# A two-layer graph network on one core: the gate's bias moved from TensorE to VectorE, the negative branch of the leaky ReLU from VectorE to ScalarE, and a new head

## The chip, the cores and the metric

The kernel runs on one core of one Trainium2 chip. The metric is the device time of one execution in microseconds (us), the median of several runs. A profiled execution adds, for each engine, when each instruction ran and what it waited for. TensorE (PE) multiplies matrices, VectorE (DVE) and ScalarE (ACT) work on tiles element by element and can read and write PSUM, the memory that TensorE writes to. GpSimd (POOL) works on tiles in SBUF. SyncE (SP) issues most of the transfers (DMAs).

## The reference

64 graphs of 128 nodes with 128 features each go through two layers. The adjacency `adj` holds only zeros and ones, so of the first layer's three directions only the one for relation 1 counts.

```python
h = maximum(layernorm(x), 0)
# first layer: hh = h @ W_loop.T ; g = hh @ Wg_loop.T
vals = (hh + b_loop) * sigmoid(g + bg_loop)
x = x + relu((adj == 1).T @ vals)
# second layer: graph attention
f = maximum(layernorm(x), 0)
hw = f @ W_w.T + W_b ; q = hw @ Q_w.T + Q_b ; k = hw @ K_w.T + K_b
e = q @ k.T / sqrt(128)
e = where(e >= 0, e, 0.2 * e)          # the leaky ReLU
e = where(adj == 0, -1e9, e)
x = x + relu(softmax(e) @ hw)
```

## The kernel before, in words

The 64 graphs are cut into 16 groups of 4. A tile of a group is 128x512: 128 nodes by 4 graphs of 128 columns. Everything is in 32-bit floats; one 128x128 product of such floats shows in the trace as two matmuls (x8 for a group of four).

Each engine has a program of its own, a list of calls written out by hand (`tensor_program`, `vector_program`, `scalar_program`, `pool_program`, `sync_program`), and takes its calls strictly in that order. Semaphores say when an input is there or a buffer is free, so a call that has to wait holds up all that stands behind it on its engine. Stages of several groups are mixed in each list: while group g is in its first layer, groups g-1 to g-3 are in the second.

The stages of a group g, with their engines:

- `first_statistics`, `first_deviation` or `both_deviations`, `first_norm_here`: mean and variance on VectorE, the root and the normalization on GpSimd.
- `turn_first` (TensorE, transposes into bank `b_v`), `relu_first` (ScalarE).
- `h_product` (TensorE, into `h_view`, half of the banks `b_hg`) and `gate_arguments` (TensorE, into `g_view`, the other half). Ahead of its four products `gate_arguments` runs one bf16 matmul of 512 columns, `spread` times `parts`, that puts the gate's bias into the bank (three bf16 parts of it, in rows 0, 32 and 64 of `parts`).
- `gate_tanh` (ScalarE, sigmoid by way of tanh), `bias_h` (VectorE, the bias of h), `gated_values` (VectorE).
- `one_hot` (ScalarE), `relational` (TensorE), `residual` (VectorE).
- `second_statistics`, `second_norm`, `turn_second`, `relu_second` in the same way, then `v_product`, `v_to_sbuf`, `hw_product`, `hw_to_sbuf` and `scores` (TensorE, into bank `b_e`). `hw_product` writes into both halves of `b_hg`, so it waits until `gate_tanh` and `bias_h` of an earlier group have read them.
- `take_mask` (VectorE, masks the scores in place), `steep_branch` (VectorE, 128x512, the negative branch of the leaky ReLU into `steep`), `scores_to_logits` (VectorE, four fused sums with a minimum), `exponentials` (ScalarE), `turn_p` (TensorE), `pT_to_sbuf` (ScalarE), `weighted` (TensorE, into `b_pv`), `invert_sums` (VectorE), `attention` (ScalarE), `add_attention` (GpSimd), `store` (SyncE).

The last group (15) runs some of these in halves of two graphs, with `e` of the second half in bank `b_agg`. Its `weighted` waits for `attention` of group 14, which reads the same bank.

Ahead of the groups stands the head: weights are loaded, turned and multiplied (`turn_gate_weights`, `gate_product`, `turn_score_weights`, `query_key_products`, `score_products`), and `fold_gate_rows` and `fold_gate_rest` make `parts` out of bias rows that were loaded three times each.

## Time and profile before

| | |
|---|---|
| median of 3 runs | 147.43 us (147.39 to 147.52) |
| the profiled execution, whole | 147.22 us |
| its span in the trace | 145.4 us |
| busy in the span: TensorE / weight loads | 134.4 / 120.6 us |
| VectorE / GpSimd / ScalarE | 122.2 / 113.0 / 104.8 us |
| granted TensorE clock | 0.995 of full speed |

The span runs from the first to the last event of the trace; 1.8 us of the execution lie around it. An engine's busy time is the union of its instructions' times: instructions overlap a little, so the distance from one start to the next (the pitch), not the duration, is what one more instruction costs a full engine. The profile also gives the chain that ended last, followed back from the end through whatever released each step.

### The profile page before, as it was taken

The page shows a single profiled execution, that of the slowest core. Times are in us where ns is not written, and L with a number is a line of the kernel's source. Part 1 is how long each engine was busy: PE and PEld are TensorE (multiplying, and loading weights), DVE is VectorE, ACT ScalarE, POOL GpSimd, SP SyncE. Part 2 cuts the span into 40 slices and gives each one's busy share as a digit, 9 for nine tenths or more (in the row PEclk, how much of TensorE's full clock was granted, in tenths as well). Part 3 has the DMA queues.
Part 4 walks back from the last instruction along what each step waited for, and adds up shares of the span by engine and source line. Part 5 has one row for each costly group of instructions (what it writes and reads, how often), then busy time and mean ns, then how long its engine had stood idle before and what let it go on. Part 6 is the DMA issues. An engine that isn't in the chain of part 4 may idle for free.

```text
span 145.4 us, 3735 instructions
## 1 busy us (share of the span) xinstructions
PE 134.4 (92%) x1045; PEld 120.6 (83%) x1045; DVE 122.2 (84%) x527; ACT 104.8 (72%) x286; POOL 113.0 (78%) x212
## 2 busy tenths in 40 slices
PE   7699969999999999999999999999999998999830
PEld 2379958989898989989898989898989896989620
DVE  0999988979998989899989999998789697898760
ACT  0556764475695987699789689885698958799910
POOL 8688799995969796999999896989698936763330
PEclk9999999999999999999999999999999999999997
DMA  3798270204220527040555500422002050023143
GB/s 88 214 297 216 77 198 21 72 2 144 77 74 0 144 78 215 0 128 24 144 146 149 147 0 0 137 82 77 0 5 71 3 147 5 0 72 108 51 119 94
DMA packets 26136, 13.17 MB, mean 91 GB/s; under 512 B 889, under 2 KB 26114, under 8 KB 26114
## 3 DMA queue, kind: packets, MB, share of 16 engines
q1 hardware_dynamic: 25830, 12.78, 30.7%
q8 instruction: 9, 0.15, 0.4%
q10 hardware_dynamic: 284, 0.13, 0.3%
q14 instruction: 13, 0.11, 0.2%
HBM read 8.72 MB, written 4.19 MB: 89 GB/s over the span
## 4 chain that ended last, share of the span: by engine, by line
PE 79%; POOL 5%; DVE 5%; issue 3%; DMA 2%; ACT 1%; POOLq 0%; DVEq 0%
PE b_agg L1191 9%; PE b_e L1222 9%; PE b_hg L1209 9%; PE b_turn L1113 9%; PE b_v L1200 9%; PE b_pv L1231 8%; PE b_hg L1168 8%; PE b_hg L1181 8%; PE b_v L1113 5%; DMA pool_of_tiles<-in_x 2%; PE b_hg L1178 2%; POOL pool_of_tiles L400 2%; POOL pool_of_tiles L416 1%; DVE bn L745 1%; PE b_hg L1154 1%
## 5 line engine op out<-in xcount | busy, mean ns | idle before, releaser
L745 DVE BATCH_NORM_STATS2 bn<-pool_of_tiles 128x6 f32<-128x128 f32 x128 | 27.6, 277 | 3.0 <-DMA pool_of_tiles<-in_x 2.6
L409 POOL TENSOR_SCALAR pool_of_tiles<-pool_of_tiles,neg_means,roots 128x128 f32<-128x128 f32 x60 | 28.1, 480 | 1.3
L400 POOL TENSOR_SCALAR pool_of_tiles<-pool_of_tiles,neg_means,roots 128x128 f32<-128x128 f32 x60 | 27.0, 463 | 0.5
L416 POOL TENSOR_TENSOR pool_of_tiles<-att,pool_of_tiles 128x512 f32<-128x512 f32 x15 | 19.0, 1273 | 6.6 <-ACT att L509 6.6
L379 POOL TENSOR_TENSOR roots<-variances,minus_half 128x8 f32<-128x8 f32 x13 | 21.3, 1641 | 0.0
L545 ACT ACTIVATE p<-logits,neg_max 128x128 f32<-128x128 f32 x64 | 20.5, 399 | 0.6 <-DVE neg_max L843 0.6
L1191 PEld LDWEIGHTS b_agg<-vals,onehot 128*128 128x128 f32 x128 | 15.9, 191 | 4.0 <-issue 3.8
L1231 PE MATMUL b_pv<-hW,pT 128*128 128x129 f32 x128 | 17.1, 276 | 1.0 <-ACT att L509 0.7
L509 ACT ACTIVATE att<-b_pv,rinv 128x128 f32<-128x128 f32 x60 | 17.1, 373 | 1.0 <-DVE rinv L865 1.0
L1191 PE MATMUL b_agg<-vals,onehot 128*128 128x128 f32 x128 | 17.1, 277 | 0.6 <-issue 0.6
L1209 PE MATMUL b_hg<-w_hw,pool_of_tiles 128*128 128x130 f32 x128 | 17.2, 276 | 0.0
L1209 PEld LDWEIGHTS b_hg<-w_hw,pool_of_tiles 128*128 128x128 f32 x128 | 15.9, 191 | 1.5 <-issue 1.4
L1231 PEld LDWEIGHTS b_pv<-hW,pT 128*128 128x128 f32 x128 | 15.6, 191 | 1.5 <-DVE pT L883 0.9
L1181 PEld LDWEIGHTS b_hg<-w_hg,pool_of_tiles 128*128 128x128 f32 x120 | 15.8, 192 | 1.2 <-issue 0.7
L1222 PE MATMUL b_e<-pool_of_tiles,vT 128*128 128x128 f32 x124 | 16.5, 275 | 0.0
L1200 PE MATMUL b_v<-pool_of_tiles,w_v 128*128 128x512 f32 (+1 forms) x32 | 16.0, 580 | 0.0
L1168 PE MATMUL b_hg<-w_hg,pool_of_tiles 128*128 128x128 f32 x120 | 15.8, 275 | 0.0
L1181 PE MATMUL b_hg<-w_hg,pool_of_tiles 128*128 128x128 f32 x120 | 15.8, 275 | 0.0
L1222 PEld LDWEIGHTS b_e<-pool_of_tiles,vT 128*128 128x128 f32 x124 | 15.1, 192 | 0.0
L1168 PEld LDWEIGHTS b_hg<-w_hg,pool_of_tiles 128*128 128x128 f32 x120 | 14.7, 192 | 0.5 <-issue 0.5
L843 DVE CUSTOM_DVE_ANT_0 logits<-b_e,steep 128x128 f32<-128x128 f32 x62 | 14.2, 283 | 0.5
L523 ACT ACTIVATE onehot<-adj 128x512 f32<-128x512 int32 x16 | 10.2, 647 | 5.3 <-PE b_agg L1191 5.3
(148 smaller groups left out, 273.8 us busy)
## 6 DMA issues: line engine op xcount, KB each, us to landing
adj<-in_adj SPq DMA_DIRECT2D x16, 256.0 KB, 2.9
pool_of_tiles<-in_x SPq DMA_DIRECT2D x15, 256.0 KB, 2.8
out<-pool_of_tiles SPq DMA_DIRECT2D x15, 256.0 KB, 2.3
out<-pool_of_tiles SPq DMA_DIRECT2D x2, 128.0 KB, 2.8
pool_of_tiles<-in_x ACTq DMA_DIRECT2D x1, 128.0 KB, 2.9
pool_of_tiles<-in_x SPq DMA_DIRECT2D x1, 128.0 KB, 2.6
W_loop<-in_L_gnn_W_loop SPq DMA_DIRECT2D x1, 64.0 KB, 2.1
Wg_loop<-in_L_gnn_Wg_loop SPq DMA_DIRECT2D x1, 64.0 KB, 2.0
```

The lines of the kernel that those rows point to most:

```text
L379: pool.tensor_tensor(roots[r][:, :, :], variances[r][:, :, :], minus_half[:, :].rearrange("p (k b) -> p k b", k=2), ALU.pow).then_inc(S["r ...
L400: ins = pool.tensor_scalar(graph(xn0[r], b), graph(x[g % X_RING], b), neg_means[m][:, 0, b:b + 1], rstd[0][m][:, b:b + 1], ALU.add, ALU.mult)
L409: ins = pool.tensor_scalar(graph(xn1[r], b), graph(x1[g % Y_RING], b), neg_means[r][:, 1, b:b + 1], rstd[1][r][:, b:b + 1], ALU.add, ALU.mult)
L545: ins = nc.scalar.activation(graph(p[r], b), graph(logits[r], b), ACT.Exp, bias=neg_max[r][:, b:b + 1], scale=-1.0)
L745: ins = nc.vector.bn_stats(bn[k][r][:, b, :], graph(tile, b))
L1168: ins = nc.tensor.matmul(h_view[:, b, :], graph(h0T[g % 2], b), w_hg[:, 0:D], start=True, stop=True)
L1181: ins = nc.tensor.matmul(g_view[:, b, :], graph(h0T[g % 2], b), w_hg[:, D:2 * D], start=False, stop=b == PER - 1)
L1191: ins = nc.tensor.matmul(graph(b_agg, b), graph(onehot[g % 2], b), graph(vals[g % 2], b), start=True, stop=True)
L1200: nc.tensor.matmul(out_bank[:, c], w_v[:, :], h1T[g % 2][:, c], start=True, stop=True).then_inc(S["v"], 1)
L1209: ins = nc.tensor.matmul(hg_view[:, b, 0:HW_COLS], graph(h1T[g % 2], b), w_hw[:, :], start=True, stop=True)
L1222: ins = nc.tensor.matmul(graph(e, b), graph(vT[g % 2], b), graph(h1T[g % 2], b), start=g < LAST, stop=g < LAST or b == graphs_of(half)[-1])
L1231: ins = nc.tensor.matmul(pv_view[:, b, 0:D + 1], graph(pT[g % 2], b), hW[g % 2][:, b, 0:D + 1], start=True, stop=True)
```

## The change

It has four parts, and new call orders for all five engines.

- **Gate bias.** The bf16 matmul in `gate_arguments` is gone. After the products VectorE adds the bias to `g_view` in place (`bias_gates`, 128x512), and `gate_tanh` waits for that. Group 0 has `bias_first_gates` (two of 128x2x256).
- **Negative branch.** `steep_branch` is now ScalarE's: four Relu activations of 128x128 per group with scale -0.8 and a bias column each, where VectorE had one 128x512 instruction. In group 15 they are two and two.
- **Head.** Each bias row is loaded once, into one partition, and one matmul (`spread_rows`) spreads them over 128 partitions; `fold_rows` moves them to SBUF. Bias columns are loaded by three DMAs of 128x1 instead of being made by matmuls. The score weights are turned ahead of the gate weights. `parts`, `rest` and their five VectorE instructions are gone, a matmul of 128 columns in `score_products` too, and another is folded into its neighbour.
- **Small ones.** GpSimd no longer makes `neg_means` and subtracts the mean itself. The very last store is issued from ScalarE's queue, the one ahead of it still from SyncE's.

```diff
         def gate_arguments(pe, S, g, vals=0, hwS=0, h_biased=0, tanh=0):
...
-            nc.tensor.matmul(g_view[:, :, :], spread[:, :], parts[:, D:2 * D].unsqueeze(1).to_broadcast([128, PER, D]),
-                             start=True, stop=False)
             for b in range(PER):
-                ins = nc.tensor.matmul(g_view[:, b, :], graph(h0T[g % 2], b), w_hg[:, D:2 * D], start=False, stop=b == PER - 1)
+                ins = nc.tensor.matmul(g_view[:, b, :], graph(h0T[g % 2], b), w_hg[:, D:2 * D], start=True, stop=True)
...
+        def bias_gates(dve, S, g):
+            dve.wait_ge(S["hg"], g + 1)
+            nc.vector.tensor_tensor(g_view[:, :, :], g_view[:, :, :], each_graph(gate_rows[:, D:2 * D]), ALU.add)\
+                .then_inc(S["biased"], 1)
...
         def gate_tanh(act, S, g, half=None):
-            act.wait_ge(S["hg_first" if first else "hg"], g + 1)
+            act.wait_ge(S["biased_first" if first else "biased"], g + 1)
...
-        def steep_branch(dve, S, g):
-            nc.vector.scalar_tensor_tensor(by_graph(steep), by_graph(b_e), SLOPE - 1.0,
-                                           hW[g % 2][:, :, STEEP:STEEP + 1].to_broadcast([128, PER, D]), ALU.mult, ALU.max)\
-                .then_inc(S["steep"], 1)
...
+        def steep_branch(act, S, g, half=None):
+            r = g % 2
+            act.wait_ge(S["hwS"], counted_to(g, half))
...
+            for b in graphs_of(half):
+                ins = nc.scalar.activation(graph(steep, b), graph(e, b), ACT.Relu, scale=SLOPE - 1.0,
+                                           bias=hW[r][:, b, STEEP:STEEP + 1])
+            ins.then_inc(S["steep"], 1)
...
+        def spread_rows(pe):
+            pe.wait_ge(rows_in, 48)
+            nc.tensor.matmul(b_pv[:, 4 * D:7 * D], ones[:, :], bias_row[:, :], start=True, stop=True).then_inc(rows_spread, 1)
...
-            store_last(sp, S, 1)
...
                 scalar_program(act, main)
+                store_last(act, main, 1)
```

TensorE around the gate arguments of group 10, before. The rows are, in order, `turn_second(8)`, `h_product(10)`, the bias matmul, the gate arguments, `scores(7)`, `turn_p(6)` and `hw_product(8)`.

```order
114 L1113 MATMUL b_turn<-ident,pool_of_tiles 128x128 x4
115 L1168 MATMUL b_hg<-w_hg,pool_of_tiles 128x128 x4
116 L1178 MATMUL b_hg<-parts,spread 128x512
117 L1181 MATMUL b_hg<-w_hg,pool_of_tiles 128x128 x4
118 L1222 MATMUL b_e<-pool_of_tiles,vT 128x128 x4
119 L1113 MATMUL b_turn<-ident,p 128x128 x4
120 L1209 MATMUL b_hg<-w_hw,pool_of_tiles 128x130 x4
```

The same engine and group, changed. L1179 is now the gate product, L1168 `h_product`, L1198 `v_product(8)`, L1229 `weighted(6)` and L1207 `hw_product(8)`.

```order
102 L1179 MATMUL b_hg<-w_hg,pool_of_tiles 128x128 x4
103 L1118 MATMUL b_turn<-ident,p 128x128 x4
104 L1168 MATMUL b_hg<-w_hg,pool_of_tiles 128x128 x4
105 L1198 MATMUL b_v<-pool_of_tiles,w_v 128x512
106 L1229 MATMUL b_pv<-hW,pT 128x129 x4
107 L1207 MATMUL b_hg<-w_hw,pool_of_tiles 128x130 x4
```

The bias matmul is gone, and between the gate product and the `hw_product` that needs the gate's bank back stand four other calls, where two stood.

ScalarE near the end, before, from `relu_second(14)` on: `pT_to_sbuf` is L538, `attention` L509, `v_to_sbuf` L517, `exponentials` L545.

```order
142 L502 ACTIVATE pool_of_tiles<-b_turn 128x512
143 L538 ACTIVATE pT<-b_turn 128x512
144 L509 ACTIVATE att<-b_pv,rinv 128x128 x4
145 L517 ACTIVATE vT<-b_v,v_bias 128x512
146 L545 ACTIVATE p<-logits,neg_max 128x128 x4
147 L502 ACTIVATE pool_of_tiles<-b_turn 128x256
148 L509 ACTIVATE att<-b_pv,rinv 128x128 x4
149 L502 ACTIVATE pool_of_tiles<-b_agg 128x256
```

The same engine changed, from `relu_second(14)` (L498) on, up to `steep_branch(14)`.

```order
161 L498 ACTIVATE pool_of_tiles<-b_turn 128x512
162 L505 ACTIVATE att<-b_pv,rinv 128x128 x4
163 L595 ACTIVATE steep<-b_e,hW 128x128 x4
164 L534 ACTIVATE pT<-b_turn 128x512
165 L513 ACTIVATE vT<-b_v,v_bias 128x512
166 L541 ACTIVATE p<-logits,neg_max 128x128 x4
167 L498 ACTIVATE pool_of_tiles<-b_turn 128x256
168 L505 ACTIVATE att<-b_pv,rinv 128x128 x4
169 L498 ACTIVATE pool_of_tiles<-b_agg 128x256
170 L595 ACTIVATE steep<-b_e,hW 128x128 x4
```

Two `steep_branch` calls of four activations have come in; two more half calls, of group 15, follow further on, ahead of the last exponentials.

## Rows read from the trace of the kernel before

**Rows 1.** Busy time by stretch: stretch, its length, then each engine's busy us (x instructions)

```profile
5.00:30.00 25.00, 22.73 (x171) 19.91 (x170) 22.82 (x101) 14.25 (x44) 21.64 (x43) 1.00 0.53 149
30.00:120.00 90.00, 90.00 (x732) 83.67 (x731) 80.38 (x342) 72.20 (x191) 76.54 (x135) 1.00 0.28 80
120.00:137.60 17.60, 16.55 (x126) 14.44 (x125) 14.96 (x71) 16.03 (x49) 10.07 (x14) 1.00 0.15 46
```

**Rows 2.** The chain that ended last: start, length, engine, what

```profile
75.28 0.89 PE b_pv L1231 x8
...
79.25 0.22 PE b_hg L1178
79.47 0.89 PE b_hg L1181 x8
80.36 0.89 PE b_e L1222 x8
...
81.69 0.90 PE b_hg L1209 x8
...
83.02 0.89 PE b_pv L1231 x8
...
120.94 0.60 issue
```

**Rows 3.** Groups of instructions by line: busy us, mean ns

```profile
L834 DVE SCALAR_TENSOR_TENSOR steep<-b_e,hW 128x512 f32<-128x512 f32 x15 | 10.2, 682 | 0.3
L828 DVE TENSOR_TENSOR b_e<-b_e,masked 128x512 f32<-128x512 f32 x15 | 10.3, 689 | 1.4 <-PE b_e L1222 1.4
L1269 PE MATMUL b_pv<-bias_row,ones 1*128 1x128 f32 x2 | 0.5, 321 | 0.0
L1267 PE MATMUL b_pv<-c_col,A 128*128 128x1 f32 x2 | 0.4, 250 | 0.0
```

**Rows 4.** The head in order of time: start, length, engine, what

```profile
9.33 1.75 POOL L400 TENSOR_SCALAR pool_of_tiles<-pool_of_tiles,neg_means,roots 128x128 f32<-128x128 f32 x4
...
11.74 0.60 PE L1113 MATMUL b_v<-ident,pool_of_tiles 128*128 128x128 f32 x4
...
21.69 0.66 PE L1113 MATMUL b_v<-ident,pool_of_tiles 128*128 128x128 f32 x4 [1.21 <-POOL pool_of_tiles L400]
```

**Rows 5.** ScalarE in order of time, in a full stretch

```profile
62.48 0.69 ACT L517 ACTIVATE vT<-b_v,v_bias 128x512 f32<-128x512 f32 x1
63.06 1.26 ACT L545 ACTIVATE p<-logits,neg_max 128x128 f32<-128x128 f32 x4
64.23 0.57 ACT L502 ACTIVATE pool_of_tiles<-b_turn 128x512 f32<-128x512 f32 x1
64.71 0.58 ACT L555 ACTIVATE th<-b_hg 128x512 f32<-128x512 f32 x1
65.19 1.14 ACT L509 ACTIVATE att<-b_pv,rinv 128x128 f32<-128x128 f32 x4
66.24 0.60 ACT L538 ACTIVATE pT<-b_turn 128x512 f32<-128x512 f32 x1
```

**Rows 6.** The last stretch in order of time, ScalarE, TensorE and VectorE

```profile
125.49 0.60 ACT L502 ACTIVATE pool_of_tiles<-b_turn 128x512 f32<-128x512 f32 x1
...
136.91 0.69 ACT L545 ACTIVATE p<-logits,neg_max 128x128 f32<-128x128 f32 x2 [0.24 <-DVE neg_max L843]
...
137.55 1.14 ACT L509 ACTIVATE att<-b_pv,rinv 128x128 f32<-128x128 f32 x4
...
138.84 1.13 PE L1231 MATMUL b_pv<-hW,pT 128*128 128x129 f32 x8 [0.74 <-ACT att L509]
...
140.64 0.75 DVE L889 TENSOR_TENSOR pool_of_tiles<-att,pool_of_tiles 128x256 f32<-128x256 f32 x2
```

**Rows 7.** The last two stores, by their line: duration min/median/max ns, starts

```profile
L260 SPq DMA_DIRECT2D out<-pool_of_tiles x2: 469/705/941, 141.1 to 142.1; - x2
...
DMA to landing us min/median/max: 2.8/2.8/2.8
```

More of the change, by code:

```diff
@@ L636, in scalar_program @@
             mask(act, S, 4)
+            exponentials(act, S, 3)
+            attention(act, S, 2)
+            steep_branch(act, S, 4)
+            relu_second(act, S, 5)
+            relu_first(act, S, 8)
             mask(act, S, 5)
-            v_to_sbuf(act, S, 4)
-            exponentials(act, S, 3)
-            relu_second(act, S, 5)
+            pT_to_sbuf(act, S, 3)
             gate_tanh(act, S, 7)
-            attention(act, S, 2)
-            pT_to_sbuf(act, S, 3)
-            relu_first(act, S, 8)
@@ L1576, in scalar_again @@
                 nc.scalar.activation(vT[0][:, :], b_v[:, :], ACT.Identity, bias=v_bias[:, 0:1]).then_inc(S["vT"], 1)
+                act.wait_ge(S["scores"], again("scores", g))
+                act.wait_ge(S["hwS"], again("hwS", g))
+                for b in range(PER):
+                    ins = nc.scalar.activation(graph(steep, b), graph(b_e, b), ACT.Relu, scale=SLOPE - 1.0,
+                                               bias=hW[0][:, b, STEEP:STEEP + 1])
+                ins.then_inc(S["steep"], 1)
                 act.wait_ge(S["logits"], again("logits", g, PER, PER))
```

709 lines of the change are left out of this document (343 added, 366 removed), and 1 row of the table NAMES.

## The prediction

> **What bounds the kernel now.** I read the stretches first [rows 1]. The reader is to see that from 30 to 120 us TensorE is busy 90.00 of 90.00 us, while VectorE has 80.38 and ScalarE 72.20; from 120 to 137.6 that turns round, with ScalarE at 16.03 of 17.60 us, TensorE at 16.55, VectorE at 14.96 and GpSimd at 10.07; TensorE's calls there have gaps and ScalarE's hardly, as the fourth view shows. A busy TensorE can still be one that overlaps badly, so I took the chain of waits second [rows 2]: through the whole middle it is nothing but TensorE calls laid end to end, from one `weighted` at 75.28 to the next at 83.02, 7.74 us a group. In this stretch the time is TensorE's list, and what leaves that list leaves the time, as long as the others keep up. In the head, third, the list waits for others: the transposes of group 1 start at 11.74, 0.66 us after GpSimd's norm of that group, which runs from 9.33 to 11.08, and the transposes of group 3 stand 1.21 us for GpSimd [rows 4]. In the tail, fourth, ScalarE runs almost without a gap from `relu_second(14)` at 125.49 to the last exponentials at 136.91 and `attention(14)` at 137.55, for which the last `weighted` waits 0.74 us [rows 6].
>
> **The bias matmul.** In the chain it takes 0.22 us [rows 2], so I take 0.216 us each (the chain shows 0.21 and 0.22); 15 of them make 3.24 us. From `score_products` go a matmul of 128 columns from one partition and one single-column product. The first counts two instructions at a mean of 321 ns that overlap; two matmuls take some 0.42 us of the list; the second, two at 250 ns, some 0.21 [rows 3]. Together 3.24 + 0.42 + 0.21 = 3.87 us, all behind 11.74 us. What goes ahead of that (the bias columns' matmuls, the two bias matmuls of group 0) I cost at nothing: GpSimd's norm of group 1 hides it. That norm needs VectorE's statistics of group 1, which now stand behind both halves of `first_norm(0)` instead of between them. The second half has to wait for GpSimd's second root, so the statistics come some 0.9 us later; GpSimd gets 0.3 back for the `neg_means` it no longer makes, and its norm ends at 11.7 instead of 11.08. So the transposes of group 1 stay at 11.7, now with GpSimd right in front of them. If the norm were not late, the head could give 0.6 us more; if the three column loads or the spread rows come late, up to 1 us less. From there I walked the changed lists to group 2's `relational`: it ends at 22.9 against 24.1 before, where the removed work explains 1.06 and the shorter wait for GpSimd 0.26 (0.95 instead of 1.21).
>
> **VectorE.** It loses `steep_branch`, 682 ns, and gets `bias_gates`, for which the nearest row is the masking of the scores, an add in place in PSUM of the same size, 689 ns [rows 3]. That is nothing per group; VectorE has 80.38 of 90.00 us now and has to do the same in 87.6, 92% instead of 89%. Its price is in the order, below under the second rival. GpSimd gets 0.2 to 0.3 us a group back; it has no part in the sum.
>
> **ScalarE.** It gets four activations of 128x128 a group from PSUM, each with a column operand. The nearest row is `attention`: four of the same size out of PSUM, with a column as scale, pitch 66.24 - 65.19 = 1.05 us for four. The dearer row is the exponentials, which read SBUF with a column as bias: 64.23 - 63.06 = 1.17 us [rows 5]. Not under one full-width pass, 64.71 - 64.23 = 0.48. I take 1.05, since memory and operands are those of `attention`. In the middle, 90 us are 11.6 groups of 7.74, so ScalarE has 72.20 / 11.6 = 6.21 us a group and then 7.26, against TensorE's new 7.74 - 0.22 = 7.52. TensorE still bounds it, with 3% to spare on ScalarE.
> The Trainium skill (ScalarE: Activation LUTs, section What ACT_TABLE_LOAD costs) gives an activation with a column as bias about 280 ns + 0.833 ns per element, less 93 ns of overlap, which for 128 columns is 0.294 us, an estimate of 1.18 us for four. By that the tail below would be 0.4 us longer, and the time 0.4 us later.
>
> **The tail.** TensorE reaches `turn_second(14)` earlier by 3.87 + 0.26, and by 0.60 more because the stop at 120.94 [rows 2] was a wait for the gated values of group 15, which the new order makes ready earlier; but `scores(13)`, 0.89 us, now stands ahead of it. `relu_second(14)` so starts at 125.49 - 3.87 - 0.26 - 0.60 + 0.89 = 121.65. From there ScalarE's list to the end of the last exponentials took 137.60 - 125.49 = 12.1 us before [rows 6]. Now I add up pitches: five full-width calls of `relu_second`, `pT_to_sbuf` and `v_to_sbuf` at 0.48 to 0.58 and four of half width at some 0.35, an estimate from those (3.9 us in all), three `attention` at 1.05 (3.15), three groups of exponentials at 1.17 (3.5) [rows 5], three groups of steep branches at 1.05 (3.15): 13.7 us. Walking the list with its inputs, only `steep_branch(13)` waits, some 0.3 us for the mask behind the statistics of group 15. So 14.1 us, 2.0 more than before; the last exponentials end at 135.75, `attention(14)` follows as before, and the last `weighted` starts at 136.95 instead of 138.84: 1.9 us earlier. This is where half of TensorE's gain is given back.
> The last store. Both were issued from SyncE's queue, and the first holds it for 941 ns, until 142.06; the second lands 2.8 us later [rows 7]. Its data is there at 141.4, when the second add is over [rows 6]. From ScalarE's queue it can go at 141.45: 0.6 us less.
>
> **The sum.** -1.9 - 0.6 = -2.5 us. The walks have no unforeseen wait in them, and the old order too had 1.21 and 0.60 us of those; I keep 0.5 us for them. 147.22 - 2.5 + 0.5 = 145.2 for an execution like the profiled one. The median lies 0.21 us above that execution, so the forecast for the median is 145.4.
>
> **Rivals.**
> *ScalarE becomes the bound in the middle.* For it: 7.26 of 7.52 us, and 7.38 with the dearer pitch, leaves 0.14 to 0.26 us a group for all its waits, where it now stands idle 17.80 of 90 us [rows 1]. Each group's negative branch stands in line between `take_mask` and `scores_to_logits`, two VectorE calls, and a ScalarE call ahead of it may itself wait for a bank. Against it: many of today's waits are only there because ScalarE is early. If each of 11 groups takes 7.75 instead of 7.52, 2.5 us are lost and the time is 147.9, slower than before; it decides from 0.2 us a group on. The Trainium skill (same page, section Rules for kernel authors) says that relu, max, add and mul belong on VectorE and not on ScalarE; by this rule it is this rival that comes out.
> *The bank of the gate is held longer.* Gate product, then VectorE, then tanh, then the bank is free for `hw_product`; it was gate product, tanh. One VectorE pass of 0.69 and one of tanh at 0.58 with the handovers make 1.4 us. The old order left 81.69 - 80.36 = 1.33 us between the two [rows 2], the new one for group 10 leaves four calls, 0.44 + 0.89 + 0.86 + 0.89 = 3.08. So 1.7 us are spare, against a queue on VectorE that may hold four statistics (1.17 us) or a group of logits (0.84) ahead of the add, or both: 2.0. If TensorE waits 0.15 us in each of 13 groups, 2.0 us go and it is 147.4, no change; with 0.3 it is slower.
> *The tail is not ScalarE's.* If the end follows TensorE as the middle does, the gain is 3.87 + 0.26 + 0.60 + 0.6 = 5.3 us, 142.1. For it only that the walk may be too slow; against it 16.03 of 17.60 us busy before 3 us are added. Half way, 143.7, is what I would take for it.
>
> **How the numbers follow.** Forecast as worked out, 0.60, with a range of its own from 144.2 to 146.6; ScalarE as the bound 0.16; the bank 0.14; the tail not ScalarE's 0.10. What a measurement tells from no change is 0.2%, 0.3 us. The first and last count as faster, and of the two others the part with small waits, about a third of the bank's case (0.05) and a fifth of ScalarE's (0.03): faster 0.78. What lies near 147.4 in both is the same, 0.07, and the rest slower, 0.15. The range leaves out the slow ends of the first two rivals and the far end of the third: 143.6 to 147.4.
>
> **What would show it.** Right: TensorE busy without a gap from 30 to some 115 us with 7.52 us a group in the chain; the steep branches at 1.05 us for four; `turn_first(1)` at 11.7; from `relu_second(14)` to the last exponentials 14 us in which ScalarE hardly stops; the last store issued within 0.1 us of its add. Wrong: waits of TensorE for `th` or for VectorE's results spread over the middle; a chain that runs through `steep` there; a head that ends later than 22.9 us with the third `relational`; a tail under 13 us.

## The result, and the profile after

The changed kernel takes 182.11 us (181.89 to 183.81, 4 runs), the kernel before 147.48 us on the same chip: ratio 1.241, interval 1.232 to 1.250. The forecast was 145.4 us, with a range up to 147.4. It was wrong by 37 us, and in sign. The profiled execution took 182.21 us, 180.4 of them in the span.

First the stretches, as in [rows 1]: stretch, its length, busy us of TensorE, weight loads, VectorE, ScalarE and GpSimd, then granted clock, DMA share and GB/s.

```profile
5.00:30.00 25.00, 19.70 (x117) 15.89 (x118) 18.18 (x78) 11.08 (x35) 20.78 (x27) 0.86 0.47 130
30.00:120.00 90.00, 71.83 (x548) 64.04 (x547) 65.55 (x280) 63.82 (x181) 87.43 (x103) 0.98 0.24 69
```

In the middle TensorE went from 90.00 of 90.00 us to 71.83. VectorE and ScalarE, the two engines that the change loads and that both inner rivals were about, are less busy than I counted on, at 65.55 and 63.82, as fewer groups pass in the same time (9.8 us each from group 2 to 15, by the starts of `relational` at 28.57 and 155.39). GpSimd, "no part in the sum", went from 76.54 to 87.43. The chain that ended last says the same, by engine, before and then changed, and so do four groups of the changed kernel:

```profile
PE 79%; POOL 5%; DVE 5%; issue 3%; DMA 2%; ACT 1%; POOLq 0%; DVEq 0%
...
POOL 61%; PE 14%; issue 10%; DVE 7%; ACT 2%; DMA 2%; SPq 1%; POOLq 1%; DVEq 0%; ACTq 0%
...
L405 POOL TENSOR_SCALAR pool_of_tiles<-pool_of_tiles,moments,roots 128x128 f32<-128x128 f32 x60 | 48.7, 823 | 1.1
L396 POOL TENSOR_SCALAR pool_of_tiles<-pool_of_tiles,moments,roots 128x128 f32<-128x128 f32 x60 | 48.9, 827 | 0.5
...
L846 DVE TENSOR_TENSOR b_hg<-b_hg,rows 128x512 f32<-128x512 f32 x15 | 10.4, 692 | 13.7 <-PE b_hg L1179 13.7
L595 ACT ACTIVATE steep<-b_e,hW 128x128 f32<-128x128 f32 x62 | 18.0, 391 | 1.7 <-issue 1.7
```

L405 and L396 are `second_norm` and `first_norm_here`, 823 and 827 ns for one graph. Their rows of before:

```profile
L409 POOL TENSOR_SCALAR pool_of_tiles<-pool_of_tiles,neg_means,roots 128x128 f32<-128x128 f32 x60 | 28.1, 480 | 1.3
L400 POOL TENSOR_SCALAR pool_of_tiles<-pool_of_tiles,neg_means,roots 128x128 f32<-128x128 f32 x60 | 27.0, 463 | 0.5
```

Same shape, same engine, as many instructions; `x + (-mean)` is now written `x - mean`. The two operations that I had argued about came out as costed: the gate's bias 692 ns against the 689 of [rows 3], and four negative branches on ScalarE at a pitch of 1.00 us, against 1.05 taken. Four rows of ScalarE in the tail, to be read beside [rows 6], show it (162.05 - 161.05), and the length of the tail, from `relu_second(14)` at 159.55 to the end of the last exponentials at 173.23, 13.7 us:

```profile
159.55 0.60 ACT L498 ACTIVATE pool_of_tiles<-b_turn 128x512 f32<-128x512 f32 x1 [1.94 <-PE b_turn L1118]
...
161.05 1.17 ACT L595 ACTIVATE steep<-b_e,hW 128x128 f32<-128x128 f32 x4
162.05 0.66 ACT L534 ACTIVATE pT<-b_turn 128x512 f32<-128x512 f32 x1
...
171.78 1.45 ACT L541 ACTIVATE p<-logits,neg_max 128x128 f32<-128x128 f32 x4
```

From the figures of the Trainium skill (ScalarE: Activation LUTs, What ACT_TABLE_LOAD costs) the prediction worked out an estimate of 1.18 for these four; this trace decides for 1.00.

The chain of the changed kernel in the middle, start, length, what, in place of the TensorE calls of [rows 2]:

```profile
39.82 2.35 POOL pool_of_tiles L405 x3
42.17 3.11 POOL pool_of_tiles L396 x4
...
45.37 0.20 POOL variances L373
...
45.65 1.66 POOL roots L376
```

Eight normalizations at 0.78 us are 6.2 us a group, with the root 1.66 and `add_attention` 1.3: 9.2 us of GpSimd against the 7.5 of TensorE's list. The waits from 30 to 150 us name it too (us in total, times, longest):

```profile
PEld b_turn L1118 <- POOL pool_of_tiles L405: 15.9, 9, 3.3
...
PE b_turn L1118 <- POOL pool_of_tiles L405: 13.5, 9, 2.4
...
PE b_v L1118 <- POOL pool_of_tiles L396: 10.1, 9, 2.1
```

### The profile page after: what moved, and what is told of

Same layout as the page of the kernel before. It is cut to its first block, busy times and chain, and to the rows that moved or that the text cites. A ratio compares the mean times of both kernels' runs of the same rounds, so it can differ in the third digit from the quotient of the medians.

```text
span 180.4 us, 3717 instructions
## 1 busy us (share of the span) xinstructions
PE 140.9 (78%) x1017; PEld 120.8 (67%) x1017; DVE 124.2 (69%) x519; ACT 120.0 (66%) x349; POOL 151.7 (84%) x192
## 4 chain that ended last, share of the span: by engine, by line
POOL 61%; PE 14%; issue 10%; DVE 7%; ACT 2%; DMA 2%; SPq 1%; POOLq 1%; DVEq 0%; ACTq 0%
POOL pool_of_tiles L405 23%; POOL pool_of_tiles L396 22%; POOL roots L376 8%; POOL pool_of_tiles L412 6%; DVE bn L777 2%; PE b_hg L1157 2%; PE b_turn L1118 2%; DMA W_wb<-in_L_gnn_W_w 2%; PE b_v L1118 2%; PE b_hg L1168 1%; PE b_hg L1179 1%; PE b_v L1198 1%; POOL variances L373 1%; PE b_e L1220 1%; DVE moments L782 1%
## 5 line engine op out<-in xcount | busy, mean ns | idle before, releaser
L405 POOL TENSOR_SCALAR pool_of_tiles<-pool_of_tiles,moments,roots 128x128 f32<-128x128 f32 x60 | 48.7, 823 | 1.1
L396 POOL TENSOR_SCALAR pool_of_tiles<-pool_of_tiles,moments,roots 128x128 f32<-128x128 f32 x60 | 48.9, 827 | 0.5
L412 POOL TENSOR_TENSOR pool_of_tiles<-att,pool_of_tiles 128x512 f32<-128x512 f32 x15 | 19.6, 1314 | 10.3 <-ACT att L505 10.3
L1118 PE MATMUL b_turn<-ident,pool_of_tiles 128*128 128x128 f32 x64 | 10.8, 291 | 16.6 <-POOL pool_of_tiles L405 16.6
L490 ACT ACTIVATE pool_of_tiles<-b_v 128x512 f32<-128x512 f32 (+1 forms) x16 | 9.3, 582 | 17.3 <-PE b_v L1118 17.2
L498 ACT ACTIVATE pool_of_tiles<-b_turn 128x512 f32<-128x512 f32 (+1 forms) x16 | 9.5, 592 | 17.1 <-PE b_turn L1118 17.1
L1118 PEld LDWEIGHTS b_turn<-ident,pool_of_tiles 128*128 128x128 f32 x64 | 7.0, 142 | 19.7 <-POOL pool_of_tiles L405 19.4
L846 DVE TENSOR_TENSOR b_hg<-b_hg,rows 128x512 f32<-128x512 f32 x15 | 10.4, 692 | 13.7 <-PE b_hg L1179 13.7
L595 ACT ACTIVATE steep<-b_e,hW 128x128 f32<-128x128 f32 x62 | 18.0, 391 | 1.7 <-issue 1.7
L1229 PEld LDWEIGHTS b_pv<-hW,pT 128*128 128x128 f32 x128 | 15.8, 191 | 4.9 <-ACT pT L534 2.6
L1229 PE MATMUL b_pv<-hW,pT 128*128 128x129 f32 x128 | 17.5, 279 | 1.7 <-ACT pT L534 1.0
L1118 PE MATMUL b_v<-ident,pool_of_tiles 128*128 128x128 f32 x62 | 10.1, 284 | 10.9 <-POOL pool_of_tiles L396 10.8
L1207 PE MATMUL b_hg<-w_hw,pool_of_tiles 128*128 128x130 f32 x128 | 17.1, 277 | 0.7 <-issue 0.7
L1207 PEld LDWEIGHTS b_hg<-w_hw,pool_of_tiles 128*128 128x128 f32 x128 | 15.8, 191 | 2.8 <-issue 2.7
L1168 PE MATMUL b_hg<-w_hg,pool_of_tiles 128*128 128x128 f32 x120 | 16.8, 285 | 0.6 <-DVE h_biased L832 0.6
```

The source lines that it names most:

```text
L396: ins = pool.tensor_scalar(graph(xn0[r], b), graph(x[g % X_RING], b), mv[0][m][:, b, 0:1], rstd[0][m][:, b:b + 1], ALU.subtract, ALU.mult)
L405: ins = pool.tensor_scalar(graph(xn1[r], b), graph(x1[g % Y_RING], b), mv[1][r][:, b, 0:1], rstd[1][r][:, b:b + 1], ALU.subtract, ALU.mult)
L412: pool.tensor_tensor(x1[r][:, :], att[g % 2][:, :], x1[r][:, :], ALU.add).then_inc(S["y"], 1)
L595: ins = nc.scalar.activation(graph(steep, b), graph(e, b), ACT.Relu, scale=SLOPE - 1.0, bias=hW[r][:, b, STEEP:STEEP + 1])
L1118: ins = nc.tensor.transpose(graph(bank_, b), graph(tile, b), ident[:, :])
L1168: ins = nc.tensor.matmul(h_view[:, b, :], graph(h0T[g % 2], b), w_hg[:, 0:D], start=True, stop=True)
```

## The experiments

Each run is compared with the kernel before on the same chip; ratios carry their 95% interval. "Group 2 to 15" is the time from the start of group 2's `relational` to that of group 15's, 98.46 us before. In the diffs "-" is the kernel that the run starts from.

### 1. The negated means put back

```
-  graph(x[g % X_RING], b), mv[0][m][:, b, 0:1], rstd[0][m][:, b:b + 1], ALU.subtract, ALU.mult
+  graph(x[g % X_RING], b), neg_means[m][:, 0, b:b + 1], rstd[0][m][:, b:b + 1], ALU.add, ALU.mult
   (the same in second_norm; neg_means made by GpSimd as before)
```

> The changed kernel with one of its small parts undone: GpSimd makes neg_means again and normalizes with add and mult. Everything else stays changed. Theory A (the form of GpSimd's normalization is the cost): its 120 normalizing instructions fall from a mean of 823 to 827 ns back to 460 to 480, TensorE's waits for them (27.4 us in the profile) go, and the time is that of the rest of my sum, 144.5 to 147. Theory B (GpSimd is slowed by what the others now do at the same time, such as ScalarE's steep branches or the new order): the durations stay near 820 and the time near 180.

Measured 151.73 us (149.67 to 151.9), ratio 1.029 [1.019, 1.038]. GpSimd's rows are back where they were:

```profile
L410 POOL TENSOR_SCALAR pool_of_tiles<-pool_of_tiles,neg_means,roots 128x128 f32<-128x128 f32 x60 | 28.2, 483 | 1.2
L401 POOL TENSOR_SCALAR pool_of_tiles<-pool_of_tiles,neg_means,roots 128x128 f32<-128x128 f32 x60 | 27.9, 479 | 0.5
```

So some 31 us, (1.241 - 1.029) x 147.4, hang on that one word. It doesn't bring the forecast back: the rest of the change, without the subtraction, is still slower than before by 4.2 us (2.8 to 5.6 by the interval), where 144.5 to 147 was expected. In this run's profile one cause is in the head (start, length, engine, what):

```profile
8.43 1.64 PE L1249 MATMUL b_pv<-bias_row,ones 1*128 1x384 f32 x2
10.00 3.78 PE L1162 MATMUL b_hg<-w_hg,pool_of_tiles 128*128 128x256 f32 x8
```

The eight gate products of group 0 take 3.78 us. The row of the granted clock, in 40 slices of the span and in tenths, shows why: TensorE works there at half of its clock, the 1.2 GHz level, after it stood 0.95 us for the first weights up to 5.58 us and then 0.22 us for ScalarE's fold. The length of one wait doesn't decide it: the kernel before stands 1.06 us up to 6.57 and keeps a clock of 1.00 there.

```profile
PEclk9955999999999999999999999999999999999997
```

### 2. The subtraction alone, in the kernel before

```
-  ... neg_means[m][:, 0, b:b + 1], rstd[0][m][:, b:b + 1], ALU.add, ALU.mult
+  ... mv[0][m][:, b, 0:1], rstd[0][m][:, b:b + 1], ALU.subtract, ALU.mult
   (the same in second_norm)
```

> The kernel before, in its own order, with only the 120 normalizing instructions of GpSimd changed: they read the mean itself from moments and use subtract and mult; neg_means is still made. Theory A: some 2.8 us more per group on GpSimd, which then has about 9.6 us a group and becomes the bound: 178 to 186 us. Theory B: 147 to 148 us.

Measured 175.48 us, ratio 1.195 [1.185, 1.204], with 807 and 801 ns in the rows of L409 and L400. The subtraction by itself makes the old kernel 28 us slower, a little less than the 178 to 186 us expected. Both directions agree: it is the cause of most of the loss, and needs nothing else of the change.

### 3. Operation or operand

The changed form also reads its mean with a step, out of `moments`, instead of a packed tile.

```
-  ... mv[0][m][:, b, 0:1], rstd[0][m][:, b:b + 1], ALU.subtract, ALU.mult
+  ... mv[0][m][:, b, 0:1], rstd[0][m][:, b:b + 1], ALU.add, ALU.mult
```

> The changed kernel with add in place of subtract in GpSimd's normalization, the mean still read from moments; the normalization adds the mean where it should subtract it, so that part of the computation is changed. If the operation is what costs (A1), the instruction is back at 460 to 480 ns and the time at 144 to 147 us. If the column taken out of moments, whose elements lie 8 bytes apart, is what costs (A2), it stays at 820 ns and 180 us.

Measured 150.66 us (149.85 to 151.46), ratio 1.026 [1.016, 1.036]: with the operand of the changed kernel and the operation of the old one GpSimd's two rows are at 482 and 479 ns, and the time is that of run 1 (144 to 147 us had been expected). It is the operation.

### 4. GpSimd's forms by themselves

Each form runs four times on 128x128 with nothing beside it, then the same two on VectorE.

> Only a measurement: GpSimd alone runs four 128x128 instructions of each form (add then mult, subtract then mult, add then mult with a column out of a strided tile, mult then add, mult then subtract, add alone, subtract alone) and a 128x512 add and subtract of two tensors, then VectorE runs add then mult and subtract then mult. Nothing of the reference is computed. A1: forms with subtract are near 0.78 us apart and those without near 0.43, with no other engine at work. A2: only the strided column is slow. Theory B: all near 0.43. VectorE I expect the same for both.

Groups by line (busy us, mean ns):

```profile
L67 POOL TENSOR_SCALAR mult_subtract<-x,roots,cols 128x128 f32<-128x128 f32 x4 | 3.1, 794 | 0.0
L61 POOL TENSOR_SCALAR subtract_mult<-x,cols,roots 128x128 f32<-128x128 f32 x4 | 3.1, 794 | 0.0
L69 POOL TENSOR_SCALAR add_alone<-x,cols 128x128 f32<-128x128 f32 x4 | 2.3, 602 | 0.0
L71 POOL TENSOR_SCALAR subtract_alone<-x,cols 128x128 f32<-128x128 f32 x4 | 2.3, 603 | 0.0
L65 POOL TENSOR_SCALAR mult_add<-x,roots,cols 128x128 f32<-128x128 f32 x4 | 1.7, 448 | 0.0
L63 POOL TENSOR_SCALAR add_mult_strided<-x,means,roots 128x128 f32<-128x128 f32 x4 | 1.7, 447 | 0.0
L59 POOL TENSOR_SCALAR add_mult<-x,cols,roots 128x128 f32<-128x128 f32 x4 | 1.7, 444 | 2.7 <-DMA x<-in_x 2.7
L79 DVE TENSOR_SCALAR dve_add<-x,cols,roots 128x128 f32<-128x128 f32 x4 | 1.1, 344 | 21.6 <-POOL both_subtract L73 21.6
L81 DVE TENSOR_SCALAR dve_subtract<-x,cols,roots 128x128 f32<-128x128 f32 x4 | 1.1, 343 | 0.0
L73 POOL TENSOR_TENSOR both_subtract<-x 128x512 f32<-128x512 f32 x1 | 1.0, 1038 | 0.0
L72 POOL TENSOR_TENSOR both_add<-x 128x512 f32<-128x512 f32 x1 | 1.0, 1037 | 0.0
```

On GpSimd a subtraction in either place of a two-operation TENSOR_SCALAR costs 350 ns more on 128x128; a strided column costs nothing (447 ns). As the only operation, between two tensors, or on VectorE it costs nothing more.

### 5. The head kept busy

In run 1's kernel, idle products (`keep_busy`, into a bank that nothing reads) are put into the gaps of TensorE's head.

```
-            keep_busy(1)            # ahead of the products of the weights
+            keep_busy(2)            # and 10 instead of 8 at the very start
             gate_product(pe)
+            keep_busy(1)
             turn_first(pe, S, 0, half=0)
+            keep_busy(1)
```

> The kernel with the negated means, and TensorE given idle products (512 columns, results unused) where it waits in the head: ten instead of eight ahead of the weights, two instead of one before the gate product, one before each half of the first transposes. In the run with the negated means alone the first gate products took 3.73 us for eight instructions where the kernel before took 1.72, and the granted clock was 0.86 from 5 to 30 us. Theory C (the clock of TensorE fell because it stood idle in the new head): the first gate products are back under 2 us, the spread rows fall from 1.57 to about 0.8, and the time falls by 2 to 3 us against the negated means, to about 149. Rival (the head is late by its loads and by VectorE's order, and the clock costs nothing that they do not cover): under 1 us.

Measured 149.25 us (148.99 to 149.57), ratio 1.021 [1.014, 1.027]; the granted clock from 5 to 30 us is 1.00 instead of 0.86, and the gate products take 1.99 us instead of 3.78:

```profile
9.44 1.99 PE L1162 MATMUL b_hg<-w_hg,pool_of_tiles 128*128 128x256 f32 x8
...
12.80 0.66 PE L1123 MATMUL b_v<-ident,pool_of_tiles 128*128 128x128 f32 x4 [0.92 <-POOL pool_of_tiles L401]
...
23.80 1.06 PE L1194 MATMUL b_agg<-vals,onehot 128*128 128x128 f32 x8
...
123.66 1.05 PE L1194 MATMUL b_agg<-vals,onehot 128*128 128x128 f32 x8
```

Group 2's `relational` starts at 23.80 instead of 26.14. In the ratios to the kernel before (1.029 and 1.021, with intervals that overlap) this is 1.1 us and not resolved. That the idle products did it is likely, not shown: run 8 has run 1's head without them, and there the same products took 1.99 us too. In run 3 they took 3.78 us. First run 8, then run 3:

```profile
8.92 1.99 PE L1162 MATMUL b_hg<-w_hg,pool_of_tiles 128*128 128x256 f32 x8
...
10.85 3.78 PE L1157 MATMUL b_hg<-w_hg,pool_of_tiles 128*128 128x256 f32 x8
```

So with one head the clock fell in some executions and not in others. Of the ten of runs 1, 3, 7 and 8, five took 151.46 to 151.9 us and five 148.53 to 149.85; none of the eight of runs 5 and 6, which have idle products added, took over 149.6. In run 3 the profile gives a granted clock of 1.00 from 5 to 30 us all the same: there only the durations tell it. What is left in run 5, 3.0 us by its ratio, doesn't come from the clock. Runs 11 to 16 start from this kernel.

### 6. Gate weights first

Run 1's kernel with the gate weights turned ahead of the score weights (`turn_score_weights` three calls later), more idle products, and VectorE's fold behind both halves of `first_norm(0)`.

> The kernel with the negated means, and the order of the head put back in part: gate weights turned before score weights on TensorE, with three idle products behind them instead of one, and on VectorE fold_turned behind both halves of the first norm. Theory C and the late load of W_wb together (it landed 3.2 us after its issue and TensorE waited until 5.6 for it): TensorE's first norm transposes start near 6.5 instead of 7.3, the clock stays up, and the time falls by 3 to 4 us, to about 148. If the load alone is at fault and the clock falls again: by about 1 us.

Measured 149.16 us, ratio 1.020 [1.013, 1.026], as run 5 and not the 148 expected. The gates start at 8.49 and group 2's `relational` at 23.38; the transposes of group 1 only move from 12.80 to 12.38. They wait for GpSimd's norm of that group in both, 1.45 us here, so TensorE's order in the head isn't what is late.

### 7 and 8. Is VectorE or ScalarE the bound of the middle?

In run 1's kernel, once without `bias_gates` for groups 1 to 15, once with one activation of 128x512 for the negative branch instead of four.

```
-            for b in graphs_of(half):
-                ins = nc.scalar.activation(graph(steep, b), graph(e, b), ACT.Relu, scale=SLOPE - 1.0,
-                                           bias=hW[r][:, b, STEEP:STEEP + 1])
+            nc.scalar.activation(steep[:, c], e[:, c], ACT.Relu, scale=SLOPE - 1.0,
+                                 bias=hW[r][:, first, STEEP:STEEP + 1]).then_inc(S["steep"], 1)
```

> The kernel with the negated means, without bias_gates in groups 1 to 15: tanh reads the products as they are and waits for them alone, so the gate's bias is left out there. Theory D (the pass over VectorE between the gate products and tanh, and VectorE's load, are what holds TensorE up in the middle, where from relational of group 2 to that of group 15 the negated-means run takes 99.96 us against 97.5 worked out): that stretch falls to 98 us or less. Theory E (ScalarE's load is what holds it up): it stays within 0.7 us of 99.96.

> The kernel with the negated means, with one 128x512 activation for each negative branch instead of four of 128x128; all four graphs then get the bias column of the first, so this part of the computation is changed. It takes some 0.5 us per group from ScalarE. Theory E: the stretch from relational of group 2 to that of group 15 falls to 98 us or less. In either case the tail, which I hold to be ScalarE's, falls by about 1.3 us: from relu_second(14) to the end of the last exponentials 12.6 instead of 13.9 us.

Group 2 to 15 takes 100.04 us without the bias and 99.83 with the short branch, against 99.96 in run 1 and 99.86 in run 5. Neither VectorE's 0.69 us nor some 0.4 us of ScalarE's a group is worth anything in the middle, with GpSimd as it is there. The two inner rivals of the prediction, ScalarE as the bound and the bank of the gate held longer, are not what loses time in the middle. (Times: 149.17 and 151.64 us for the first, at granted clocks of 0.991 and 0.969; 148.53 for the second, ratio 1.015 [1.007, 1.023]. From `relu_second(14)` to the last exponentials the second takes 13.2 us, where 12.6 was expected.)

### 9. The last store alone, in the kernel before

```
             store_last(sp, S, 0)
-            store_last(sp, S, 1)
...
                 scalar_program(act, main)
+                store_last(act, main, 1)
```

> The kernel before with one thing changed: the second half of the last store is issued from ScalarE's queue, ahead of nothing else, instead of behind the first half on SyncE's. Theory (the step of the prediction): the first half holds SyncE's queue for 941 ns, so the second half is issued 0.6 us late; add to end of span falls from 4.76 us to 4.2 to 4.3 (negated-means run: 4.24), everything before it is unchanged, and the time falls by 0.5 us, ratio 0.9966. Rival: the landing is set by what the first half still moves; the store is issued earlier and lands when it did, ratio 1.000.

Measured 145.72 us (145.47 to 146.85, 12 runs) against 146.83 (17 runs), ratio 0.9961 [0.9929, 0.9993]; the ratio is that of the means, 146.00 and 146.61. The step holds, and this version is faster than both kernels, by 0.4% against the one before. The second half is now issued at 141.37 and not at 142.06 [rows 7]:

```profile
141.04 0.37 SPq L260 DMA_DIRECT2D out<-pool_of_tiles  x1
141.37 0.43 ACTq L260 DMA_DIRECT2D out<-pool_of_tiles  x1
```

The span of this execution is 1.4 us shorter than before, 144.0 against 145.4; 0.7 is the issue, and most of the rest the landing, 2.0 us instead of 2.8. That isn't the queue's work: in run 2, with both stores on SyncE's queue, they landed in 2.0 us too, and neither issue took over 0.49 us. So the 941 ns of [rows 7] is the price of one execution, and the ratio, not a trace, gives the size of this step.

### 10. The negative branch alone, in the kernel before

```
+            steep_branch(act, S, g)    # in scalar_program, about two calls ahead of exponentials(g)
-            steep_branch(dve, S, g)    # the sign of its column turned, as in the changed kernel
```

> The kernel before with the negative branch alone moved to ScalarE (four 128x128 activations a group from PSUM, column operand with its sign turned); bias matmuls, GpSimd's negated means, head and stores stay. Each steep branch stands about two ScalarE calls ahead of its exponentials. Theory: in the middle TensorE's list sets the time and ScalarE has room, so group 2's to group 15's relational stays at 98.5 us (98.0 to 99.0); from relu_second(14) to the end of the last exponentials it takes 13.9 us instead of 12.1, as in the negated-means run; time +1.8 us, ratio 1.012. Rival A: ScalarE is too full already with 7.3 of 7.7 us a group, and the middle takes 100 us or more, ratio 1.022 or above. Rival B: VectorE's relief (0.68 us a group) is worth something to the middle: under 98 us, ratio 1.005 or less.

Measured 159.51 us, ratio 1.083 [1.076, 1.090], and group 2 to 15 takes 106.9 us. Theory and rival B are out. By its numbers rival A is met, by its reason it isn't: from 30 to 120 us ScalarE is busy 80.41 of 90.00 us here and 83.52 in run 5, whose middle takes 99.86 us. VectorE's waits from 30 to 130 us (total, times, longest):

```profile
DVE logits L867 <- ACT steep L596: 19.1, 11, 2.8
```

VectorE masks the scores, then stands until ScalarE comes round to the branch. Of the 12.7 us, 3.2 are lost by the `relational` of group 13 and 4.0 more by that of group 14, where my placing of one call holds up the masks (ScalarE stands 3.6 us there for a bank). So this run says nothing of the size of the move in a good order; it does show that it needs an order made for it. The changed kernel's order is such a one: in run 5 VectorE waits 3.4 us for `steep` in the whole span.

### 11 and 12. The tail's branches back on VectorE, first try

Run 5's kernel with the branches of groups 13 to 15 on VectorE, ahead of their logits; a small operation turns the sign of the column. Run 12 also puts `turn_second(14)` back ahead of `scores(13)`.

```
+            nc.vector.tensor_scalar(steep_col[r][:, two], hW[r][:, two, STEEP], -1.0, 0.0, ALU.mult, ALU.add)
+            nc.vector.scalar_tensor_tensor(by_graph(steep)[:, two, :], by_graph(e)[:, two, :], SLOPE - 1.0, ...)
```

> The kernel with negated means and a busy head (e5), and the negative branch of groups 13, 14 and 15 back on VectorE (one pass of 128x512 each, in halves for 15, plus a 128x4 sign change of the column, about 0.1 to 0.2 us); groups 0 to 12 stay on ScalarE. Theory: the tail's list is ScalarE's, so taking 3.2 us from it gives most of the difference between 13.9 and 12.1 us back: relu_second(14) to the end of the last exponentials 12.3 us (12.0 to 12.8), time 1.6 us under e5's, ratio 1.010. Rival: VectorE's own list with the statistics and norms of group 15 and the masks takes ScalarE's place, 13.2 us or more, ratio 1.016 or above.

> The kernel of e11 with TensorE's turn_second(14) put back ahead of scores(13), as in the kernel before. Theory: scores(13), 0.9 us, ahead of turn_second(14) is one of the terms by which relu_second(14) came later than the shorter list allowed; relu_second(14) starts 0.9 us earlier (at 125.5 instead of 126.4), and since the end follows from group 15's chain behind it, the time falls by 0.4 to 0.9 us against e11, ratio 1.005. Rival: GpSimd's or VectorE's part of group 14 and 15 is late instead (relu_second(14) moves by less than 0.3 us), or group 13's scores are now late: no change against e11 or up to 0.5 us more.

Measured 150.93 and 150.61 us, ratios 1.025 [1.019, 1.032] and 1.027 [1.022, 1.032]: no faster than run 5 with its 1.021. From `relu_second(14)` to the end of the last exponentials it takes 15.5 us, not 12.3. Two of the small sign changes are long, and each lies beside GpSimd's add (run 11, in order of time):

```profile
133.71 1.27 POOL L419 TENSOR_TENSOR pool_of_tiles<-att,pool_of_tiles 128x512 f32<-128x512 f32 x1 [4.32 <-ACT att L512]
...
133.72 1.29 DVE L888 TENSOR_SCALAR steep_col<-hW 128x4 f32<-128x4 f32 x1
...
138.64 1.27 POOL L419 TENSOR_TENSOR pool_of_tiles<-att,pool_of_tiles 128x512 f32<-128x512 f32 x1 [3.66 <-ACT att L512]
...
138.91 1.03 DVE L888 TENSOR_SCALAR steep_col<-hW 128x2 f32<-128x2 f32 x1
```

A TENSOR_SCALAR of VectorE on four columns takes 1.29 us and ends as GpSimd's add does (134.98 and 135.01); with GpSimd idle it takes 0.16. The Trainium skill (SBUF — State Buffer, Who interferes with whom) says that the two engines share a pair of ports as an exclusive lock, and that VectorE's `tensor_scalar` can want it; these rows agree. In run 12 `relu_second(14)` moved from 126.15 to 125.88, with the whole program ahead of it 0.27 us earlier: the exchange of the two calls is worth nothing.

### 13, 14 and 15. The tail in place, GpSimd's order, both

Run 13 has the branch where the kernel before had it, and ScalarE turns the sign of the stored columns once. Run 14 exchanges calls in `pool_program`:

```
-            add_attention(pool, S, 3)
             both_deviations(pool, S, 7)
             second_norm(pool, S, 7)
+            add_attention(pool, S, 3)
```

(and three more such pairs, for the second norms of groups 4, 5 and 13).

> The kernel of e5 with the negative branch of groups 13, 14 and 15 on VectorE, now where the kernel before had it (right behind take_mask, ahead of the last norms) and with no operation of its own for the sign: ScalarE turns the sign of the two stored columns once, in two one-column activations behind gate_tanh(15). (Left out: the sign is not turned back for the second pass over unusual inputs, which these inputs don't call for.) Theory: the 1.8 us that the tail takes longer than before are ScalarE's three groups of negative branches; from relu_second(14) to the end of the last exponentials 12.3 us (12.0 to 12.8) instead of 13.9, time 1.4 to 1.6 us under e5's 147.3 of span. Rival: VectorE's list takes its place, 13.3 us or more, as in e11 (15.5).

> The kernel of e5 with four pairs of calls exchanged in GpSimd's list: second_norm(4) ahead of add_attention(0), second_norm(5) ahead of first_norm(8), second_norm(7) with its deviations ahead of add_attention(3), second_norm(13) with its deviation ahead of add_attention(9). Theory: TensorE's weight loads wait 2.0 us in the middle for GpSimd's second norms (0.27, 0.24, 1.06, 0.45), because another call of 1.3 to 1.7 us stands ahead of them; group 2's to group 15's relational takes 98.4 us instead of 99.9 (97.8 to 98.8) and the time falls by 1.2 to 1.5 us against e5. Rival: GpSimd, 94% busy from 60 to 90 us, is short of time and not badly ordered: the waits come back a call later (first norms, x1 buffers), 99.5 us or more, no change.

> The kernel of e5 with the edits of e13 and of e14 together (left out: as e13). Theory: they add up, 2.6 to 3.1 us under e5, span 144.4, ratio 0.99 to 0.995 against the kernel before. Rival: the gain of e14 in the middle is lost in the tail to the chain of group 15, as e12's 0.9 us were: no better than e13.

Run 13: 148.11 us (10 runs), ratio 1.009 [1.006, 1.012], against 1.021 in run 5. `relu_second(14)` to the last exponentials: 13.1 us, less than 13.9 and more than the 12.3 of theory; ScalarE then waits 0.92 us for the logits of group 13:

```profile
126.43 0.60 ACT L504 ACTIVATE pool_of_tiles<-b_turn 128x512 f32<-128x512 f32 x1 [0.35 <-PE b_turn L1147]
...
128.76 1.43 DVE L823 TENSOR_SCALAR pool_of_tiles<-pool_of_tiles,moments,roots 128x128 f32<-128x128 f32 x2
...
130.77 1.28 ACT L547 ACTIVATE p<-logits,neg_max 128x128 f32<-128x128 f32 x4 [0.92 <-DVE neg_max L908]
...
138.84 0.69 ACT L547 ACTIVATE p<-logits,neg_max 128x128 f32<-128x128 f32 x2 [0.23 <-DVE neg_max L908]
```

So some 0.8 us of the 1.8 that the tail lost is ScalarE's load by the trace (the ratios say 1.7 us of the time). Most of what remains is in the second row: ahead of those logits VectorE normalizes two graphs of group 15 in 1.43 us, beside GpSimd's add from 128.58 to 129.85, and the next two, without it, in 0.60. One of the four instructions takes 1176 ns, the median 340. So 0.8 of ScalarE's 0.92 us of wait comes from VectorE held up beside GpSimd, as in run 11; no run took this away.

Run 14: 150.13 us, ratio 1.020 [1.013, 1.027], no gain; group 2 to 15 takes 100.56 us. The waits of TensorE's weight loads for the second norms (L410) went from 2.0 to 1.1 us, those for the first norms (L401) from 0.5 to 2.2. Run 5, then run 14, from 24 to 124 us:

```profile
PEld b_turn L1123 <- POOL pool_of_tiles L410: 2.0, 4, 1.1
...
PEld b_v L1123 <- POOL pool_of_tiles L401: 0.5, 2, 0.3
```

```profile
PEld b_v L1123 <- POOL pool_of_tiles L401: 2.2, 4, 0.9
...
PEld b_turn L1123 <- POOL pool_of_tiles L410: 1.1, 2, 0.7
```

The rival is right: an exchange only hands the lateness on. Run 15: 148.94 us, ratio 1.013 [1.008, 1.019], no better than run 13 and far from the 0.99 to 0.995 expected; group 2 to 15 takes 100.74 us.

### 16. A tenth of GpSimd's work taken away

```
-            pool.tensor_tensor(x1[r][:, :], att[g % 2][:, :], x1[r][:, :], ALU.add)
+            pool.tensor_tensor(x1[r][:, 0:D], att[g % 2][:, 0:D], x1[r][:, 0:D], ALU.add)
```

> The kernel of e5, order unchanged, in which GpSimd's add_attention adds only the first of a group's four graphs (left out: the attention of the other three in groups 0 to 14), 128x128 instead of 128x512, so some 0.8 to 0.9 us a group less for GpSimd. Theory: GpSimd is short of time in the middle; TensorE's weight loads wait for its norms 0.5 us or less instead of 2.5, and group 2's to group 15's relational takes 98.0 to 98.6 us instead of 99.9. Rival: GpSimd is late because VectorE's statistics reach it late; the waits stay, and the stretch is 99.4 us or more.

Measured 146.9 us, ratio 1.002 [0.998, 1.006], against 1.021 for run 5. Group 2 to 15 takes 98.60 us (23.38 to 121.98), at the upper edge of what was expected, and the waits for GpSimd fall from 2.5 to 1.4 us, not to 0.5:

```profile
PEld b_turn L1123 <- POOL pool_of_tiles L410: 1.2, 2, 0.7
...
PEld b_v L1123 <- POOL pool_of_tiles L401: 0.2, 1, 0.2
```

GpSimd is busy 101.3 us in the span instead of 113.3. With every order as it is, less work on GpSimd gives back 1.3 of the 2.0 us that the changed order lacks in the middle (worked out below) and 2.3 us of the span. It doesn't show that GpSimd has more to do than before: its 113.3 us of run 5 are the 113.0 of the kernel before. What the new order changes is when its results are wanted, and over half of the waits stay.

## Why the prediction was wrong, by its own steps

**The step that failed** is the sentence "GpSimd gets 0.2 to 0.3 us a group back; it has no part in the sum". I costed what the change removes on GpSimd, the negated means, and put the rest at nothing: I took the new form of the eight normalizations at the price of the old one, though no row of before showed a subtraction in a two-operation TENSOR_SCALAR on GpSimd. It should have been bounded from both sides like the others. It costs 0.34 to 0.36 us each in these traces (823 against 480 ns, 827 against 463), 2.8 us a group. Even the rows that I showed were enough for a warning: GpSimd had 76.54 of 90.00 us in the middle [rows 1], so 13.5 us of room for 11.6 groups, 1.2 us a group. A rise of a third in the price of its norms, 3.5 us a group by [rows 4], would have used that up. The Trainium skill (GPSIMD Engine Reference, Performance versus the Vector engine) has GpSimd 1.96 times as slow as VectorE at adding two tensors. For these instructions run 4 decides: the form of before has 444 ns against VectorE's 344, 1.3 times, and the new one 794 against 343, 2.3 times. Runs 1 to 4 show this in both directions, and the cause to be the operation.

**The bias matmuls** are gone from TensorE, but their 3.9 us did not come out of the time. Measured on run 5, without the subtraction: group 2 to 15 takes 99.86 us against 98.46 before. Thirteen bias matmuls less are -2.8 us. The new order has three more calls of TensorE in that window (`hw_product(13)`, `turn_p(11)` and `weighted(11)`: 0.89 + 0.44 + 0.89), +2.2 us, which are missing behind it and so no loss. That makes 97.9; 2.0 us more were lost, and the waits for GpSimd's norms, 2.5 us of weight loads against 0.5 before, are as large. That these waits are the loss is shown in part: run 16 gives 1.3 of it back by easing GpSimd, runs 7 and 8 nothing by easing the others. I had GpSimd's list walked in the head, and nowhere else.

**The head.** Forecast: `turn_first(1)` at 11.7 and group 2's `relational` done at 22.9. Run 5: 12.80, with 0.92 us of wait for GpSimd's norm, and 24.86. The late statistics of group 1, which I had seen, cost 1.1 us and not nothing: they end 1.7 us later than before (9.38 against 7.71), not 0.9, in part as VectorE first stands 1.5 us for the turned score weights. Beyond that, TensorE's clock fell to its 1.2 GHz level in the head of the changed kernel (0.86 from 5 to 30 us, 1.00 in [rows 1]), and between runs 1 and 5 this was worth 2.3 us at group 2. I had no term for it.

**VectorE's swap** (682 to 689 ns) was right: 692, and no cost in the middle by run 7. **ScalarE's four activations** were right in size, 1.00 against 1.05, and ScalarE didn't become the bound of the middle (run 8). **The tail**: from `relu_second(14)` to the last exponentials I forecast 14.1 us; it takes 13.7 in the changed kernel, 13.9 in runs 1 and 5. What failed there is only the start of that stretch, 126.42 in run 5 against 121.65. **The last store** was to give 0.6 us: 0.57 us by the ratio of run 9. The traces scatter too much to size it: from the last add to the end of the span before has 4.76 us, run 1 has 4.24, run 5 has 4.0 and run 9 has 3.4.

**The rivals.** None was this. The first two were on the engines that the change names as loaded, the third on TensorE; the outcome came from an engine on which the change looks like a saving, and none of my signs of being wrong named GpSimd.

**The account of the 35.0 us of span** (180.4 against 145.4): 30.4 for the subtraction on GpSimd (run 1 has 150.0); 2.7 between runs 1 and 5, of them 2.3 at group 2, where TensorE's clock is the difference, in those executions where it falls; and 1.9 between run 5 and before: 0.7 at group 2, 1.4 more by group 15, -1.2 up to `relu_second(14)` as calls now lie ahead, +1.8 for the tail from there to the last exponentials, -0.8 from the last add to the end. The last figure is low, since the profiled execution of before is one of its longer ones (147.22 us, where its median beside run 5 is 146.01): on one chip run 5 is 3.0 us slower, and about 1 us of that is in no row here.

Open is what makes TensorE's clock fall in some executions, whether the tail gains what VectorE lost beside GpSimd in run 13 if the two are kept apart, and whether an order exists in which the swap of VectorE and ScalarE gains anything: none of the versions of the changed kernel that were run was faster than the kernel before.

## What to carry to other kernels

An instruction whose operation changes is a new instruction, even with the same shape, engine and meaning: give it a price of its own with bounds, above all on the engine that has the least room per group. Count each engine's work per group against the bound before deciding that it has no part in the sum; an engine at 85% in the middle is one small price away from the chain. And where a change bundles several edits, run the separable ones by themselves: here one of them alone, the last store from another queue, was faster than both kernels.

## What the runs showed of the hardware that was not expected

- GpSimd's TENSOR_SCALAR on 128x128 floats has three prices: 444 to 448 ns for add and multiply in either order, 602 to 603 for one operation alone (add or subtract), 794 for two operations with a subtraction among them. Fewer operations aren't cheaper: an addition with a multiplication behind it is 158 ns faster than the addition alone.
- Adding two tensors and subtracting them cost GpSimd the same, 1037 and 1038 ns on 128x512, and VectorE's two forms differ by 1 ns.
- VectorE's TENSOR_SCALAR on 128x4 took 0.16 us alone and up to 1.29 us beside a GpSimd add, ending with it (run 11; 1.28 in run 12).
- With one and the same head TensorE ran at 1.2 GHz in some executions and at 2.4 GHz in others: the first gate products took 3.78 us in runs 1 and 3 and 1.99 in run 8, and the times lie some 2 us apart (five of ten executions each). The granted clock of the profile gave 0.86 from 5 to 30 us in run 1 and 1.00 in run 3, with the same durations, so the durations are the safer sign.
- Two 128x256 stores at the very end landed in 2.8 us in one execution and in 2.0 in others, with one queue (run 2) as with two (run 9).
